# Projections and scores on one ring of four PSUM banks

## The chip, the core and the metric

The kernel runs on one core of a Trainium2 chip. TensorE (PE in the profile) multiplies matrices into PSUM, VectorE (DVE) and ScalarE (ACT) work on vectors and read PSUM, GpSimd (POOL) works on vectors, and SyncE (SP) starts most transfers. Each engine runs its own instructions in order and waits for others by semaphores. PSUM has eight banks here, each 128 partitions by 512 floats. The metric is the device time of one execution in microseconds; lower is better.

## The reference

A recommender with attention over a user's history: 512 users, 200 history rows each, 128 features projected to 64.

```
cand = candidate @ Wi + bi
hist = history @ Wi + bi
hidden = relu((cand @ Wq)[:, None, :] + hist @ Wk)
scores = where(position < length, hidden @ Wv, -1e9)
attn = softmax(scores, axis=1)
interest = sum over positions of attn * hist
avg = sum over positions of hist * mask / length
x = concat(interest, cand, avg), then three layers of relu(batchnorm(x @ W + b)), then sigmoid(x @ Wo + bo)
```

## The kernel before

The 512 users are two halves of 256, which stand on partitions 0 to 63 and 64 to 127. Two users of each half make a pair of columns; a **quad** is two such columns, 400 positions wide, and fills one PSUM bank of 128 x 400 floats. A **unit** is two quads, and there are 64 units and 128 quads. The program is written by hand: the order on each engine is the order of the loops in its block, and a wait is an explicit `wait_ge` on a semaphore.

A quad goes through these steps. `project(g)` (line 422) multiplies history by `Wi` into a bank of `hist_ps`, in two halves: `half_project(g, 0)` and then the second half of the quad before, `half_project(g - 1, 1)`, each four matmuls of 64 x 400. On VectorE `masked_sum(g)` (line 573) reads that bank twice, once for each column, masks by length, writes `kept` in SBUF and adds up `hist_sum`; each of the two counts `masked_summed` up by one. `keys(unit)` (line 435) multiplies `kept` by `Wk` into the two banks of `key_ps`, one set for all units, and ScalarE's `relu(unit)` (line 315) reads those with four operations into `hidden` and counts `relu_done`; the next unit's keys wait for all four.

Four units make a superblock. For each, `score(j)` (line 449) multiplies `hidden` by `Wv` into the one bank `score_ps`; VectorE takes the `maximum(j)`, ScalarE the exponent, VectorE inverts the sum, and GpSimd's `split(j)` makes `parts`. Eight units behind the projections, `spread_attn(unit)` (line 461) multiplies `parts` out into the two banks of `attn_ps`, and VectorE's `attended_sum(unit)` (line 583) multiplies those with `kept` and adds; the next spread waits until the four products of the one before are done. The last superblocks are shorter (two units each), and small dense layers (`mlp_stage`) follow, in PSUM banks that are free by then.

On TensorE a unit is project, keys (of the unit two before), project, spread (of the unit eight before), and in every fourth unit a score behind that. On VectorE it is sum, sum, four attended products, and in every fourth unit a maximum and a little later an inversion. In unit 3 VectorE also makes one reciprocal of all lengths (line 637), and in unit 60 the first part of the averages (`mean`, line 609).

The bank of a projection is set by `g % HIST_BANKS`, three in rotation, and the wait for it stands in `project` (lines 428 and 429):

```
wait(pe, masked_summed, 2 * (g - HIST_BANKS + 1))
half_project(g, 0)
```

So quad g waits until the sums of quad g - 3 are done. A score waits for the maximum of the score before (line 453). History is loaded by SyncE unit by unit into six slots of SBUF; a slot is free when its unit is projected.

Of the kernel before, what the change touches and what calls it, by code (L numbers as in the profile page):

```python
# [24 lines left out]
UNIT_PAIRS = 4  # L25
HIST_BANKS = 3
FIRST_HALVED = 2
# [10 lines left out]
SCORE_AT = SB_UNITS + KEY_LAG  # L38
SCORED_IN = {SB_START[j] + SCORE_AT: j for j in range(LAST - 1)}

WARMUPS = 8
# [21 lines left out]
def build(nc, hist_dram, cand_dram, params_dram, lens_dram, out_dram):  # L63
    with ExitStack() as ctx:
# [15 lines left out]
        def key_weights(h):  # L80
# [53 lines left out]
        z1 = hist_ps[:, 0:2, 0:HALF]  # L134
        z2, z3, z4 = (bank.rearrange("p (h n) -> p h n", h=2)
                      for bank in (hist_ps[0:HID2, 2, :], hist_ps[0:HID3, 2, :], score_ps[0:1, :]))

# [8 lines left out]
        def key_banks(unit):  # L146
            return hist_ps[:, 0:2, :] if unit == UNITS - 1 else key_ps

# [165 lines left out]
        def _(act):  # L314
# [46 lines left out]
            act.wait_ge(cand_product, 1)  # L361
            act.activation(cand[:, :], score_ps[:, 0:HALF], ACT.Identity, bias=param("bi")).then_inc(cand_ready, 1)
            act.wait_ge(query_ready, 1)
# [19 lines left out]
        def _(pe):  # L383
            def keep_busy():
                pe.matmul(score_ps[:, 0:QCOLS], warmup[:, 0:128], warmup[:, :], start=True, stop=True)  # L385

            def queries():
# [12 lines left out]
                for h in range(2):  # L400
                    product = pe.matmul(score_ps[64 * h:64 * h + 64, 0:HALF], param("wi"),
                                        candT[:, h, :, :].rearrange("f g v -> f (g v)"), start=True, stop=True)
                product.then_inc(cand_product, 1)

            def whole_project(g):
                pe.wait_ge((first_quad_landed, batch_landed[0])[g], 16)
                for h in range(2):
                    product = pe.matmul(hist_ps[64 * h:64 * h + 64, g, 0:QCOLS], param("wi"),
                                        history[:, 0, h, 2 * g:2 * g + 2, :].rearrange("f p s -> f (p s)"),
                                        start=True, stop=True)  # L410
                product.then_inc(hist_ready, 1)

            def half_project(g, half):
                unit, at = divmod(g, 2)
                rows = slice(64 * half, 64 * half + 64)
                for h in range(2):
                    product = pe.matmul(hist_ps[64 * h:64 * h + 64, g % HIST_BANKS, 0:QCOLS], param("wi", rows),  # L417
                                        history[rows, unit % LOAD_SLOTS, h, 2 * at:2 * at + 2, :].rearrange("f p s -> f (p s)"),
                                        start=(half == 0), stop=(half == 1), skip_group_check=True)
                product.then_inc((half_projected, hist_ready)[half], 1)  # L420

            def project(g):
# [26 lines left out]
            def score(j):  # L449
                start, end = SB_START[j], SB_START[j + 1]  # L450
                pe.wait_ge(relu_done, UNIT_PAIRS * end)

                wait(pe, max_ready, j)
                for k in range(end - start):
                    for c in range(4):
                        quad = (2 * (start + k) + c // 2) % HID_SLOTS
                        product = pe.matmul(score_ps[32 * c:32 * c + 32, 0:SEQ], wv_rows[:, c % 2, k, :],  # L457
                                            hidden[:, quad, c % 2, :], start=(k == 0), stop=(start + k == end - 1))
# [21 lines left out]
            def mlp_stage(n, stage):  # L480
# [14 lines left out]
                if stage == 1:  # L495
# [28 lines left out]
            for unit in range(UNITS):  # L524
# [47 lines left out]
        def _(dve):  # L572
            def masked_sum(g):
# [3 lines left out]
                for u in range(2):  # L577
                    col = 2 * g + u
                    dve.scalar_tensor_tensor(out=kept[:, g % KEPT_SLOTS, u, :], in0=item[:, :], scalar=pair_len[:, col:col + 1],  # L579
                                             in1=hist_ps[:, g % HIST_BANKS, u * SEQ:(u + 1) * SEQ], op0=ALU.is_lt, op1=ALU.mult,  # L580
                                             accum_out=hist_sum[:, col:col + 1]).then_inc(masked_summed, 1)
# [13 lines left out]
            def maximum(j):  # L595
# [4 lines left out]
                wait(dve, exp_done, j - 1)  # L600
                dve.tensor_tensor_reduce(scores[:, bank, :], score_ps[:, 0:SEQ], mask_bias[:, bank, :], -1.0, 3e38,  # L601
                                         ALU.add, ALU.min, neg_max[:, bank:bank + 1]).then_inc(max_ready, 1)
# [121 lines left out]
```

## Time and profile before

| | us |
|---|---|
| runs, median of 3 (lowest to highest) | 213.23 (212.33 to 213.26) |
| profiled execution | 213.45 |
| its span, first to last instruction | 211.4 |
| TensorE busy (share of the span) | 198.2 (94%) |
| VectorE busy | 176.3 (83%) |
| ScalarE busy | 105.7 (50%) |
| GpSimd busy | 68.7 (33%) |
| granted TensorE clock, mean over the span | 0.986 |

Busy time is an average over stages. A matmul's end is modelled and matmuls overlap, so the distance between starts says more than the busy share. In a timeline a row is a run of alike instructions: its start, its time, what it is and how many, and in brackets the idle time of the engine before it and what ended that.

### The profile page before, as it was taken

How to read it: one execution, taken by the hardware profiler on the slowest of the kernel's cores; microseconds unless marked ns; L12 is line 12 of the kernel's file. 1: busy time of each engine (PE TensorE's matmuls, PEld its weight loads, DVE VectorE, ACT ScalarE, POOL GpSimd, SP SyncE). 2: the span in 40 equal slices, each digit the busy share in tenths (PEclk: the TensorE clock that was granted, in tenths of full speed). 3: DMA queues.
4: the chain of work that ended last, by engine and by line, in shares of the span. 5: the costliest groups of instructions: out<-in, count | busy, mean ns of one | idle time of the engine just before them, and what ended most of it. 6: DMA issues, size and time to landing. Idle time of an engine off the chain costs nothing.

```text
span 211.4 us, 7330 instructions
## 1 busy us (share of the span) xinstructions
PE 198.2 (94%) x2628; PEld 93.1 (44%) x2628; DVE 176.3 (83%) x1083; ACT 105.7 (50%) x304; POOL 68.7 (33%) x124
## 2 busy tenths in 40 slices
PE   7798999999999999999999999999999999897764
PEld 3333444445454545454544545454545444452431
DVE  1457569898989999898989898999989898989950
ACT  2125555455555454555545555545455554455633
POOL 7900050462315060605042231506060504215800
PEclk9999999999999999999999999999999999999995
DMA  6999999797969789798979797988879793000000
GB/s 187 401 425 414 415 358 335 278 310 239 325 235 332 283 295 326 235 305 271 317 258 309 256 329 245 300 303 311 313 271 299 246 315 126 0 3 0 5 0 0
DMA packets 10229, 53.78 MB, mean 254 GB/s; under 512 B 1105, under 2 KB 2001, under 8 KB 10194
## 3 DMA queue, kind: packets, MB, share of 16 engines
q1 hardware_dynamic: 9906, 52.95, 71.4%
q8 instruction: 21, 0.34, 0.6%
q10 hardware_dynamic: 288, 0.37, 0.6%
q14 instruction: 14, 0.11, 0.2%
HBM read 53.32 MB, written 0.00 MB: 252 GB/s over the span
## 4 chain that ended last, share of the span: by engine, by line
PE 81%; DVE 7%; DMA 4%; issue 2%; ACT 2%; POOL 1%; SPq 1%; DVEq 0%; ACTq 0%; POOLq 0%
PE hist_ps L417 42%; PE key_ps L445 20%; PE score_ps L457 11%; PE attn_ps L475 6%; DMA history<-history_dram 4%; DVE scratch L592 3%; DVE kept L579 3%; PE score_ps L512 1%; DVE inv_len L637 1%; PE hist_ps L488 1%; PE hist_ps L504 1%; ACT hidden L323 1%; ACT x L339 1%; PE hist_ps L499 0%; ACT result L351 0%
## 5 line engine op out<-in xcount | busy, mean ns | idle before, releaser
L323 ACT ACTIVATE hidden<-key_ps,query 128x200 f32<-128x200 f32 x252 | 87.0, 428 | 64.2 <-PE key_ps L445 64.2
L417 PE MATMUL hist_ps<-history,params 64*64 64x400 f32 x1008 | 113.5, 506 | 3.3 <-DVE kept L579 1.9
L579 DVE SCALAR_TENSOR_TENSOR kept<-item,lens,hist_ps 128x200 f32<-128x200 f32 x256 | 95.0, 418 | 21.5 <-PE hist_ps L417 19.3
L592 DVE CUSTOM_DVE_ANT_0 scratch<-attn_ps,kept 128x200 f32<-128x200 f32 x240 | 73.1, 360 | 1.6 <-PE attn_ps L475 1.6
L417 PEld LDWEIGHTS hist_ps<-history,params 64*64 64x64 f32 x1008 | 39.1, 132 | 37.3 <-issue 34.9
L445 PE MATMUL key_ps<-kept,params 64*64 64x400 f32 x504 | 55.4, 502 | 0.0
L268 POOL TENSOR_SCALAR attn<-weights,inv_sum 128x200 f32<-128x200 f32 x17 | 7.3, 432 | 124.6 <-DVE inv_sum L607 124.6
L445 PEld LDWEIGHTS key_ps<-kept,params 64*64 64x64 f32 x504 | 18.2, 132 | 27.9 <-DVE kept L579 22.0
L457 PE MATMUL score_ps<-hidden,wv_rows 128*32 128x200 f32 x512 | 25.3, 336 | 1.5 <-ACT hidden L323 1.5
L475 PEld LDWEIGHTS attn_ps<-parts,spread 64*64 64x64 bf16 x480 | 13.9, 106 | 27.4 <-POOL parts L281 10.4
L475 PE MATMUL attn_ps<-parts,spread 64*64 64x200 bf16 x480 | 22.2, 249 | 0.8 <-POOL parts L281 0.7
L592 DVE DVE_READ_ACCUMULATOR2_ANT attended<- 128x1 f32 x256 | 21.0, 82 | 0.0
L579 DVE DVE_READ_ACCUMULATOR kept<-item,lens,hist_ps 128x1 f32 x256 | 21.0, 82 | 0.0
L331 ACT ACTIVATE weights<-scores,neg_max 128x200 f32<-128x200 f32 x17 | 7.8, 462 | 25.6 <-DVE neg_max L601 25.6
L457 PEld LDWEIGHTS score_ps<-hidden,wv_rows 128*32 128x32 f32 x512 | 14.8, 109 | 8.4 <-issue 2.7
L260 POOL TENSOR_SCALAR mask_bias<-item,lens 128x200 f32<-128x200 f32 x17 | 16.3, 961 | 1.6
L273 POOL TENSOR_TENSOR rest<-attn,part_a 128x200 f32<-128x200 f32 x17 | 9.6, 565 | 1.4
L281 POOL TENSOR_TENSOR parts<-rest,part_b 128x200 bf16<-128x200 f32 x17 | 9.6, 565 | 1.4
L270 POOL TENSOR_SCALAR part_a<-weights,inv_sum,params 128x200 bf16<-128x200 f32 x17 | 8.5, 501 | 0.0
L275 POOL TENSOR_SCALAR part_b<-rest,params 128x200 bf16<-128x200 f32 x17 | 7.3, 432 | 1.7
L601 DVE CUSTOM_DVE_ANT_0 scores<-score_ps,mask_bias 128x200 f32<-128x200 f32 x17 | 6.1, 361 | 0.7 <-PE score_ps L457 0.7
L385 PE MATMUL score_ps<-warmup 128*128 128x400 bf16 x14 | 4.2, 451 | 1.1 <-DVE warmup L618 1.1
(69 smaller groups left out, 59.9 us busy)
## 6 DMA issues: line engine op xcount, KB each, us to landing
history<-history_dram SPq DMA_DIRECT2D x63, 800.0 KB, 5.3
history<-history_dram SPq DMA_DIRECT2D x2, 400.0 KB, 5.2
candT<-candidates_dram SPq DMA_DIRECT2D x1, 256.0 KB, 6.2
params<-parameters_dram SPq DMA_DIRECT2D x1, 248.5 KB, 12.4
params<-parameters_dram ACTq DMA_DIRECT2D x1, 226.5 KB, 2.7
lens_raw<-lengths_dram ACTq DMA_DIRECT2D x1, 136.5 KB, 4.0
probability<-result SPq DMA_DIRECT2D x1, 2.0 KB
```

The lines of the kernel that those rows point to most:

```text
L260: pool.tensor_scalar(mask_bias[:, j % 2, :], item[:, :], row_len[:, j:j + 1], MASKED, ALU.is_ge, ALU.mult).then_inc(mask_ready, 1)
L270: pool.tensor_scalar(part_a[:, :], weights[:, bank, :], inv_sum[:, bank:bank + 1], param("keep1"), ALU.mult, ALU.mult).then_inc(split_step ...
L273: pool.tensor_tensor(rest[:, :], attn[:, :], part_a[:, :], ALU.subtract).then_inc(split_steps, 1)
L281: pool.tensor_tensor(parts[:, bank, :], rest[:, :], part_b[:, :], ALU.subtract).then_inc(parts_ready, 1)
L323: act.activation(hidden[:, g % HID_SLOTS, v, :], banks[:, v, at * SEQ:(at + 1) * SEQ], ACT.Relu, bias=query[:, 2 * g + v:2 * g + v + 1]).t ...
L331: act.activation(weights[:, bank, :], scores[:, bank, :], ACT.Exp, bias=neg_max[:, bank:bank + 1], scale=-1.0, accum_out=weight_sum[:, ban ...
L417: product = pe.matmul(hist_ps[64 * h:64 * h + 64, g % HIST_BANKS, 0:QCOLS], param("wi", rows), history[rows, unit % LOAD_SLOTS, h, 2 * at: ...
L445: product = pe.matmul(banks[64 * j:64 * j + 64, h ^ j, 0:QCOLS], key_weights(h), kept[64 * h:64 * h + 64, first:first + 2, h ^ j, :], star ...
L457: product = pe.matmul(score_ps[32 * c:32 * c + 32, 0:SEQ], wv_rows[:, c % 2, k, :], hidden[:, quad, c % 2, :], start=(k == 0), stop=(start ...
L475: product = pe.matmul(banks[64 * h:64 * h + 64, at, v * SEQ:(v + 1) * SEQ], spread[rows, TILE_ROWS * v + 2 * k + h, :], parts[rows, j % 2, :],
L579: dve.scalar_tensor_tensor(out=kept[:, g % KEPT_SLOTS, u, :], in0=item[:, :], scalar=pair_len[:, col:col + 1], in1=hist_ps[:, g % HIST_BAN ...
L592: dve.tensor_tensor_reduce(scratch[:, at, v, :], banks[:, at, v * SEQ:(v + 1) * SEQ], kept[:, q % KEPT_SLOTS, v, :], 1.0, 0.0, ALU.mult, A ...
```

## The change

`hist_ps` (three banks) and `score_ps` (one) become `ring_ps` with four banks. A table, `RING`, lists all takers of a bank in the order in which TensorE writes them: the two quads of each unit, and a score where one follows. A taker's bank is its place in the table modulo four, and it waits for the reader of the taker four places before: a quad for its two masked sums, a score for its maximum. The total of eight banks stays: `key_ps` and `attn_ps` have two each.

Three things follow from the score bank's end. The warm-up matmuls and the candidate's product go to `key_ps`, so the wait for the candidate's copy moves from the first score to the first keys. The small layers at the end use the ring's banks of the last two quads and the last two scores, and the second layer waits for the maximum of the score whose bank it takes. The keys of the last unit use the banks of the last two quads, as they did.

```diff
-HIST_BANKS = 3
+RING_BANKS = 4
...
+def ring_order():
+
+    for unit in range(UNITS):
+        yield "quad", 2 * unit
+        yield "quad", 2 * unit + 1
+        if unit in SCORED_IN:
+            yield "score", SCORED_IN[unit]
+    yield "score", LAST - 1
+    yield "score", LAST
+
+
+RING = tuple(ring_order())
+RING_AT = {taker: at for at, taker in enumerate(RING)}
...
-        hist_ps = psum("hist_ps", [128, HIST_BANKS, 512])
+        ring_ps = psum("ring_ps", [128, RING_BANKS, 512])
         key_ps = psum("key_ps", [128, 2, 512])
-        score_ps = psum("score_ps", [128, 512])
...
+        def ring_bank(kind, n):
+            return ring_ps[:, RING_AT[kind, n] % RING_BANKS, :]
...
+            def wait_bank(kind, n):
+                at = RING_AT[kind, n] - RING_BANKS
+                if at >= 0:
+                    before, m = RING[at]
+                    if before == "quad":
+                        pe.wait_ge(masked_summed, 2 * (m + 1))
+                    else:
+                        pe.wait_ge(max_ready, m + 1)
...
                 if g < QUADS:
-                    wait(pe, masked_summed, 2 * (g - HIST_BANKS + 1))
+                    wait_bank("quad", g)
                     half_project(g, 0)
...
-                wait(pe, max_ready, j)
+                wait_bank("score", j)
...
                 if stage == 2:
+                    pe.wait_ge(max_ready, SUPERBLOCKS - 1)
                     pe.wait_ge(x1_ready, n + 1)
...
                     project(2 * unit)
+                    if unit == KEY_LAG:
+                        pe.wait_ge(cand_ready, 1)
                     if unit >= KEY_LAG:
                         keys(unit - KEY_LAG)
...
                     if unit == SCORE_AT:
                         pe.wait_ge(wv_ready, 1)
-                        pe.wait_ge(cand_ready, 1)
```

Every engine has the same instructions in the same order as before; only waits and banks differ. TensorE's first projections in halves show it, up to the first keys (`half_project` is line 417 before and 444 after, `keys` 445 and 472). Before:

```order
L417 MATMUL hist_ps<-history,params 64x400 [waits batch_landed1]
L417 MATMUL hist_ps<-history,params 64x400
L417 MATMUL hist_ps<-history,params 64x400 [waits masked_summed]
L417 MATMUL hist_ps<-history,params 64x400
L417 MATMUL hist_ps<-history,params 64x400 [waits half_projected]
L417 MATMUL hist_ps<-history,params 64x400
L417 MATMUL hist_ps<-history,params 64x400 [waits masked_summed,batch_landed2]
L417 MATMUL hist_ps<-history,params 64x400
L417 MATMUL hist_ps<-history,params 64x400 [waits half_projected]
L417 MATMUL hist_ps<-history,params 64x400
L445 MATMUL key_ps<-kept,params 64x400 [waits masked_summed]
L445 MATMUL key_ps<-kept,params 64x400 x3
```

The same stretch after:

```order
L444 MATMUL ring_ps<-history,params 64x400 [waits batch_landed1]
L444 MATMUL ring_ps<-history,params 64x400 x3
L444 MATMUL ring_ps<-history,params 64x400 [waits half_projected]
L444 MATMUL ring_ps<-history,params 64x400
L444 MATMUL ring_ps<-history,params 64x400 [waits masked_summed,batch_landed2]
L444 MATMUL ring_ps<-history,params 64x400
L444 MATMUL ring_ps<-history,params 64x400 [waits half_projected]
L444 MATMUL ring_ps<-history,params 64x400
L472 MATMUL key_ps<-kept,params 64x400 [waits masked_summed,cand_ready]
L472 MATMUL key_ps<-kept,params 64x400 x3
```

Quad 3 no longer waits for a sum, since the fourth bank has had no taker yet, and the first keys wait for the candidate's copy as well.

## Rows read from the trace of the kernel before

**Rows 1.** The page, busy time by engine: us, share of the span, instructions.
```profile
PE 198.2 (94%) x2628; PEld 93.1 (44%) x2628; DVE 176.3 (83%) x1083; ACT 105.7 (50%) x304; POOL 68.7 (33%) x124
```
**Rows 2.** By windows: length, busy PE, PEld, DVE, ACT, POOL, granted clock, DMA.
```profile
24.91:173.81 148.90, 147.39 (x2076) 70.26 (x2072) 136.52 (x856) 79.16 (x236) 47.21 (x86) 1.00 0.86 294
```
**Rows 3.** Timeline of TensorE, first and last of 14 scores: start, us, instructions.
```profile
24.91 1.57 PE L457 MATMUL score_ps<-hidden,wv_rows 128*32 128x200 f32 x32
...
173.81 1.56 PE L457 MATMUL score_ps<-hidden,wv_rows 128*32 128x200 f32 x32
```
**Rows 4.** Timeline of TensorE, one block from score to score.
```profile
105.06 1.57 PE L457 MATMUL score_ps<-hidden,wv_rows 128*32 128x200 f32 x32
...
108.63 0.35 PE L475 MATMUL attn_ps<-parts,spread 64*64 64x200 bf16 x8
108.80 0.95 PE L417 MATMUL hist_ps<-history,params 64*64 64x400 f32 x8
109.73 0.90 PE L445 MATMUL key_ps<-kept,params 64*64 64x400 f32 x8
...
111.31 0.37 PE L475 MATMUL attn_ps<-parts,spread 64*64 64x200 bf16 x8
111.65 0.90 PE L417 MATMUL hist_ps<-history,params 64*64 64x400 f32 x8
112.35 0.88 PE L445 MATMUL key_ps<-kept,params 64*64 64x400 f32 x8
...
113.69 0.38 PE L475 MATMUL attn_ps<-parts,spread 64*64 64x200 bf16 x8
114.17 0.90 PE L417 MATMUL hist_ps<-history,params 64*64 64x400 f32 x8
114.87 0.88 PE L445 MATMUL key_ps<-kept,params 64*64 64x400 f32 x8
...
116.21 0.38 PE L475 MATMUL attn_ps<-parts,spread 64*64 64x200 bf16 x8
116.52 1.57 PE L457 MATMUL score_ps<-hidden,wv_rows 128*32 128x200 f32 x32
```
**Rows 5.** Timeline of VectorE in that block: sums of quads and attended sums.
```profile
108.90 0.42 DVE L579 SCALAR_TENSOR_TENSOR kept<-item,lens,hist_ps 128x200 f32<-128x200 f32 x1 [0.49 <-PE hist_ps L417]
...
111.43 0.08 DVE L579 DVE_READ_ACCUMULATOR kept<-item,lens,hist_ps 128x1 f32 x1
...
113.95 0.08 DVE L579 DVE_READ_ACCUMULATOR kept<-item,lens,hist_ps 128x1 f32 x1
...
115.82 0.08 DVE L592 DVE_READ_ACCUMULATOR2_ANT attended<- 128x1 f32 x1
```
**Rows 6.** Timeline of GpSimd in that block, the last step of the split.
```profile
110.69 0.56 POOL L281 TENSOR_TENSOR parts<-rest,part_b 128x200 bf16<-128x200 f32 x1
```
**Rows 7.** Timeline of ScalarE in that block: the reads of the keys.
```profile
108.20 1.38 ACT L323 ACTIVATE hidden<-key_ps,query 128x200 f32<-128x200 f32 x4 [0.36 <-PE key_ps L445]
110.69 1.38 ACT L323 ACTIVATE hidden<-key_ps,query 128x200 f32<-128x200 f32 x4 [1.10 <-PE key_ps L445]
113.29 1.38 ACT L323 ACTIVATE hidden<-key_ps,query 128x200 f32<-128x200 f32 x4 [1.22 <-PE key_ps L445]
```
**Rows 8.** Timelines of ScalarE and TensorE around the reciprocal of the lengths.
```profile
18.85 1.38 ACT L323 ACTIVATE hidden<-key_ps,query 128x200 f32<-128x200 f32 x4 [1.11 <-PE key_ps L445]
...
20.25 0.90 PE L417 MATMUL hist_ps<-history,params 64*64 64x400 f32 x8 [0.78 <-DVE kept L579]
20.94 0.88 PE L445 MATMUL key_ps<-kept,params 64*64 64x400 f32 x8
```
**Rows 9.** Timelines of TensorE and VectorE in the block behind 173.81.
```profile
183.72 0.90 PE L417 MATMUL hist_ps<-history,params 64*64 64x400 f32 x8 [0.91 <-DVE kept L579]
...
185.33 0.08 DVE L592 DVE_READ_ACCUMULATOR2_ANT attended<- 128x1 f32 x1
...
186.07 1.57 PE L457 MATMUL score_ps<-hidden,wv_rows 128*32 128x200 f32 x32
```

More of the change, by code:

```diff
@@ L126, in build @@
         result = sb("result", [1, 2, HALF])
-        hist_ps = psum("hist_ps", [128, HIST_BANKS, 512])
+        ring_ps = psum("ring_ps", [128, RING_BANKS, 512])
         key_ps = psum("key_ps", [128, 2, 512])
-        score_ps = psum("score_ps", [128, 512])
         attn_ps = psum("attn_ps", [128, 2, 512])
         w1 = param("w1").rearrange("p (c n) -> p c n", c=3)
-        z1 = hist_ps[:, 0:2, 0:HALF]
+        def ring_bank(kind, n):
+            return ring_ps[:, RING_AT[kind, n] % RING_BANKS, :]
+        z1_banks = RING_AT["quad", QUADS - 2] % RING_BANKS
+        z1 = ring_ps[:, z1_banks:z1_banks + 2, 0:HALF]
         z2, z3, z4 = (bank.rearrange("p (h n) -> p h n", h=2)
-                      for bank in (hist_ps[0:HID2, 2, :], hist_ps[0:HID3, 2, :], score_ps[0:1, :]))
+                      for bank in (ring_bank("score", LAST - 1)[0:HID2], ring_bank("score", LAST - 1)[0:HID3],
+                                   ring_bank("score", LAST)[0:1]))
         def superblock(unit):
@@ L146, in key_banks @@
         def key_banks(unit):
-            return hist_ps[:, 0:2, :] if unit == UNITS - 1 else key_ps
+            return ring_ps[:, z1_banks:z1_banks + 2, :] if unit == UNITS - 1 else key_ps
         warmup_cleared = sem("warmup_cleared")
@@ L361, in _ @@
             act.wait_ge(cand_product, 1)
-            act.activation(cand[:, :], score_ps[:, 0:HALF], ACT.Identity, bias=param("bi")).then_inc(cand_ready, 1)
+            act.activation(cand[:, :], key_ps[:, 0, 0:HALF], ACT.Identity, bias=param("bi")).then_inc(cand_ready, 1)
             act.wait_ge(query_ready, 1)
@@ L384, in keep_busy @@
             def keep_busy():
-                pe.matmul(score_ps[:, 0:QCOLS], warmup[:, 0:128], warmup[:, :], start=True, stop=True)
+                pe.matmul(key_ps[:, 1, 0:QCOLS], warmup[:, 0:128], warmup[:, :], start=True, stop=True)
             def queries():
@@ L400, in queries @@
                 for h in range(2):
-                    product = pe.matmul(score_ps[64 * h:64 * h + 64, 0:HALF], param("wi"),
+                    product = pe.matmul(key_ps[64 * h:64 * h + 64, 0, 0:HALF], param("wi"),
                                         candT[:, h, :, :].rearrange("f g v -> f (g v)"), start=True, stop=True)
@@ L407, in whole_project @@
                 for h in range(2):
-                    product = pe.matmul(hist_ps[64 * h:64 * h + 64, g, 0:QCOLS], param("wi"),
+                    product = pe.matmul(ring_bank("quad", g)[64 * h:64 * h + 64, 0:QCOLS], param("wi"),
                                         history[:, 0, h, 2 * g:2 * g + 2, :].rearrange("f p s -> f (p s)"),
@@ L416, in half_project @@
                 for h in range(2):
-                    product = pe.matmul(hist_ps[64 * h:64 * h + 64, g % HIST_BANKS, 0:QCOLS], param("wi", rows),
+                    product = pe.matmul(ring_bank("quad", g)[64 * h:64 * h + 64, 0:QCOLS], param("wi", rows),
                                         history[rows, unit % LOAD_SLOTS, h, 2 * at:2 * at + 2, :].rearrange("f p s -> f (p s)"),
@@ L451, in score @@
                 pe.wait_ge(relu_done, UNIT_PAIRS * end)
-                wait(pe, max_ready, j)
+                wait_bank("score", j)
+                bank = ring_bank("score", j)
                 for k in range(end - start):
@@ L456, in score @@
                         quad = (2 * (start + k) + c // 2) % HID_SLOTS
-                        product = pe.matmul(score_ps[32 * c:32 * c + 32, 0:SEQ], wv_rows[:, c % 2, k, :],
+                        product = pe.matmul(bank[32 * c:32 * c + 32, 0:SEQ], wv_rows[:, c % 2, k, :],
                                             hidden[:, quad, c % 2, :], start=(k == 0), stop=(start + k == end - 1))
@@ L579, in masked_sum @@
                     dve.scalar_tensor_tensor(out=kept[:, g % KEPT_SLOTS, u, :], in0=item[:, :], scalar=pair_len[:, col:col + 1],
-                                             in1=hist_ps[:, g % HIST_BANKS, u * SEQ:(u + 1) * SEQ], op0=ALU.is_lt, op1=ALU.mult,
+                                             in1=ring_bank("quad", g)[:, u * SEQ:(u + 1) * SEQ], op0=ALU.is_lt, op1=ALU.mult,
                                              accum_out=hist_sum[:, col:col + 1]).then_inc(masked_summed, 1)
@@ L600, in maximum @@
                 wait(dve, exp_done, j - 1)
-                dve.tensor_tensor_reduce(scores[:, bank, :], score_ps[:, 0:SEQ], mask_bias[:, bank, :], -1.0, 3e38,
+                dve.tensor_tensor_reduce(scores[:, bank, :], ring_bank("score", j)[:, 0:SEQ], mask_bias[:, bank, :], -1.0, 3e38,
                                          ALU.add, ALU.min, neg_max[:, bank:bank + 1]).then_inc(max_ready, 1)
```

## The prediction

> **What bounds the kernel now.** The page comes first: TensorE is busy 94% of the span [rows 1]. Taken at its word, that leaves a change of PSUM banks nothing to win. The view by windows says the same of the long middle, from the score product at 24.91 us to the one at 173.81: TensorE is busy 147.39 of 148.90 us at a granted clock of 1.00, and VectorE 136.52 [rows 2]. But the ends of matmuls are modelled, so a stall inside a group counts as busy. The third view, TensorE's timeline, goes by starts, and there the stalls can be read.
>
> The middle is 13 blocks of four units, each from one score product to the next; the first begins at 24.91 and the last ends at 173.81 [rows 3], 148.90 / 13 = 11.45 us each. Inside a unit TensorE projects, makes keys, projects, and spreads weights. The block from 105.06 to 116.52 [rows 4] has its undisturbed prices in its own rows: from the spread at 108.63 to the projection behind it 0.17; from the keys at 112.35 to the spread at 113.69, keys and one projection, 1.34. Against these:
> - keys at 109.73, projection, spread at 111.31: 1.58, so 0.24 too long;
> - spread at 111.31 to projection at 111.65: 0.34, so 0.17 too long;
> - spread at 113.69 to projection at 114.17: 0.48, so 0.31 too long;
> - projection at 108.80 to keys at 109.73: 0.93 against 0.70 for the same step at 111.65 to 112.35, so 0.23 too long.
>
> What ended each is read on the other engines. The sum of quad 71 ends on VectorE at 111.43 + 0.08 = 111.51, and the projection of quad 74, which needs that bank, begins at 111.65; the sum of quad 73 ends at 113.95 + 0.08 = 114.03, and quad 76 begins at 114.17 [rows 4, 5]. So the second and third stalls, 0.48 us a block, are waits for a projection bank. The fourth is the key banks: keys wait until ScalarE has read the keys before. The first ends with GpSimd's parts at 110.69 + 0.56 = 111.25, 0.06 before the spread [rows 6].
>
> **The change part by part.** No instruction is added, dropped or moved; what changes is which earlier work a projection or a score waits for.
>
> *Projections.* Before, quad g waits for the sums of quad g - 3. In the ring it waits for the fourth taker back. Eight quads and one score take banks in each block, so the first three quads behind a score still wait for quad g - 3, the fourth waits for the score's maximum, and the last four for quad g - 4. Counted in the block shown (quads 68 and 69 just before its score), quad 74 is the fifth behind the score and quad 76 the seventh: both stalled projections are among those that gain a bank. Quad 74 then waits for quad 70 and quad 76 for quad 72, whose sums lie about one and two steps further back on VectorE. Both waits go, and the question is what is late next.
>
> Times from the block's start, new against old. Up to the spread at 6.25 nothing changes: its parts come from a chain that starts with the score. The projection follows at 6.25 + 0.17 = 6.42 (before 6.59), its second half and the keys could start at 7.12. But keys need ScalarE to be done with the ones before: keys start at 4.67, ScalarE's four operations run from 110.69 for 1.38, which is 5.63 to 7.01 here, and keys begin 0.15 behind such an end (108.20 + 1.38 = 109.58, keys at 109.73) [rows 4, 7]. So keys at 7.16 (before 7.29). The next loop of the same kind: keys at 112.35, ScalarE done at 113.29 + 1.38 = 114.67 [rows 7], 2.32 later, and 0.15 for the wait, so the next keys come at 7.16 + 2.47 = 9.63. TensorE would reach them at 7.16 + 1.34 + 0.17 + 0.67 = 9.34 (a projection being half of 1.34), so the key banks are what is late: 9.63 against 9.81 before. From there to the spread 1.34, at 10.97, and from the spread to the score 0.31 as now (116.21 to 116.52): 11.28 against 11.46. **Gain 0.18 us a block**, out of 0.48 us of bank waits; the key banks take the rest back.
>
> VectorE bounds this from the other side. It has a gap of 0.49 before the sum at 108.90 [rows 5], and that start hangs on the projection behind the score, so its work in the block keeps its place relative to the score. The last spread needs the attended sums that end at 115.82 + 0.08 = 115.90, that is 10.84, and 0.06 for the wait as behind the parts [rows 6]: 10.90, just below 10.97. So no block can gain more than 0.18 + 0.07 = 0.25 without a faster VectorE. The low end I put at half, 0.09, if the two loops on the key banks run a little longer than now. I take the worked 0.18, as both loops are rows of this block: 13 x 0.18 = 2.34 (1.2 to 3.3).
>
> *The third unit.* At 20.25 a projection shows an idle of 0.78 for VectorE [rows 8], which is held by one long reciprocal. That is quad 10, before any score, so it waits for quad 6 in the ring and the wait goes. Next are its keys, at 20.94 now: they need ScalarE's end, 18.85 + 1.38 = 20.23 [rows 8], so 20.38. They also need the sum that now releases the projection at 20.25, so they cannot come before that. Gain 20.94 - 20.38 = 0.56 (bounds: half of it, and 0.69 for keys at 20.25).
>
> *The block behind 173.81.* VectorE there makes the first part of the averages, and the projection at 183.72 shows 0.91 of idle [rows 9]. It is again the seventh quad behind a score, so it no longer waits. But the spread before the next score needs attended sums that end at 185.33 + 0.08 = 185.41, and VectorE does not get faster: with 0.06 the spread starts at 185.47, against 186.07 - 0.31 = 185.76 now. TensorE is there in time: the keys need the sum that now releases 183.72, and keys and a projection from there end at 185.06. Gain 0.29 (bounds: half of it, and 0.36 with the 0.07 of a block). Behind that score the chain runs through maxima, parts and the small layers, whose order and waits are as before; it only starts earlier.
>
> *Edits costed at nothing.* The score now waits for the sums of the quad four takers back. For the score at 116.52 that is quad 74, summed by 114.87 at the latest (114.03 and two more sums of 0.42 [rows 5]), 1.5 before the score's new start at 116.34. The candidate product goes to a key bank, and the first keys wait until ScalarE has copied it: the copy stands ahead of ScalarE's first relu, with five half projections on TensorE in between. The new wait ahead of the second layer asks for a maximum that the first layer's activation, behind that maximum's exponent on ScalarE, already implies. Each costs nothing while that cover stands; the price of the first without it is a rival below.
>
> **Sum.** 0.56 + 2.34 + 0.29 = 3.19 us. The profiled execution took 213.45 us, its span 211.4 and 2.05 around it, so its like would take 210.3. The three runs have a median of 213.23, 0.22 less, and that is the number to be matched: 213.23 - 3.19 = 210.0. The bounds added up give a gain of 1.6 to 4.3, so 208.9 to 211.6.
>
> **A rule weighed.** The stalls repeat in every block. The Trainium skill's page "Perfetto Trace Analysis", section "Optimization Strategy", says that a gap that repeats on the engine that should be saturated can mean that SBUF or PSUM has too few buffers for the next tile. Here that holds of 0.48 us a block [rows 4, 5]; the other stalls end on ScalarE and GpSimd, which no ring of projection banks reaches. What it would give taken whole is the first rival.
>
> **The rivals.**
> - *All of it comes through.* Every bank wait goes and nothing is late behind it: 13 x 0.48 + 0.78 + 0.91 = 7.9, so 205.3. For it: the rule above. Against it: at 109.73, 112.35 and 114.87 keys begin only 0.15, 0.28 and 0.20 behind ScalarE's end, already now [rows 4, 7]. Chance 0.04.
> - *Half of it.* The key loop stretches with the earlier keys (ScalarE and VectorE then read PSUM at other moments), or the tail gives its part back: a gain of 1.1 to 1.6, 211.6 to 212.1. Chance 0.08.
> - *Nothing comes through.* VectorE sets the block: 136.52 of 148.90 busy [rows 2] is close. Then earlier projections only wait in their banks: 212.8 to 213.3. Against it: the gaps in VectorE's row that the late projections cause [rows 5]. Chance 0.10.
> - *Slower: the score waits in the ring.* A score had a bank of its own and now stands behind a quad's sums with TensorE's queue behind it. It decides when VectorE comes to those sums over 1.5 us later than now, for instance behind one more unit's round of 2.52 (111.51 to 114.03 [rows 5]): then 2.52 - 1.5 = 1.0 a block, 13 us, 226. Against it: those sums are bound by projections that come earlier, not later. Chance 0.04.
>
> **How the numbers follow.** My own case has 0.74. Faster by over 0.5% (1.07 us, about what a measurement of this kernel can tell from no change) means below 212.2: my case, the half and the whole, 0.74 + 0.08 + 0.04 = 0.86. Within 0.5%: 0.10. Slower: 0.04. The likeliest case spans 208.9 to 211.6; with the half gain the range reaches 212.0, and what it leaves out is the whole gain, no gain and the slower case, 0.18.
>
> **What would show it.** Right: blocks of about 11.28 us from score to score; projections that begin 0.17 behind the second and third spread; keys that begin 0.15 behind the end of ScalarE's four operations in three of four units; the 0.78 and 0.91 gone from TensorE's idle, and more of ScalarE's relus ending waits for keys. Wrong: blocks still at 11.45 with keys later behind ScalarE's end, or with VectorE without a gap behind the score (nothing came through); blocks near 10.9 (the key loop is shorter than I read it); a score that starts well behind its spread (the ring's wait).

## The result: 1% faster, with a smaller gain per block than predicted

The changed kernel takes 210.69 us (median of four runs, 210.09 to 210.84), the kernel before beside it 212.78 (four runs, 212.13 to 213.26). The ratio is 0.9899, its 95% interval 0.986 to 0.9937: a gain of 2.1 us, between 1.3 and 3.0. The prediction was 210.0 with a gain of 3.19, in a range of 208.9 to 212.0.

The profiled execution after spans 208.8 us against 211.4. Cut at the starts of the score products, and of the first keys, the two traces compare like this (from unrounded starts):

| stretch | before | after | gain | predicted |
|---|---|---|---|---|
| start to first keys | 12.90 | 12.56 | 0.34 | 0 |
| first keys to first score (holds the third unit) | 12.02 | 11.47 | 0.55 | 0.56 |
| 13 blocks, first to 14th score | 148.90 | 147.09 | 1.81 | 2.34 |
| 14th score to 15th (holds the averages) | 12.26 | 11.96 | 0.30 | 0.29 |
| 15th score to the end | 25.35 | 25.72 | -0.37 | 0 |

The first and the last line cancel. The first is when the first history rows land: TensorE's idle for them is 0.9 us after and 1.2 before, and over the twelve traces of this document the first keys start anywhere between 12.0 and 13.5. The last is TensorE's clock, below. The three terms of the sum come to 2.66 in place of 3.19, and all of the 0.53 is missing in the blocks. The medians differ by 2.1 only; where the other half microsecond lies no trace shows, and it is inside the interval. The time came out only 0.7 above 210.0, though 1.1 of the gain is missing, because the kernel before ran 0.45 faster beside it than the 213.23 that the forecast started from; that part is luck.

The page's busy times and the windows view (with the columns of [rows 1, 2], to which they answer) hardly show the gain.

```profile
PE 198.3 (95%) x2628; PEld 91.5 (44%) x2628; DVE 175.7 (84%) x1083; ACT 105.9 (51%) x304; POOL 68.8 (33%) x124
```

```profile
24.04:171.13 147.09, 146.98 (x2077) 68.65 (x2073) 135.86 (x854) 79.34 (x236) 47.26 (x86) 1.00 0.86 300
```

TensorE is "busy" for 146.98 of 147.09 us, and still some 0.7 us in each block is waiting, as the starts show: 0.23 and 0.25 in front of keys, 0.21 in front of the first spread. TensorE's timeline of one block, which answers to [rows 4] (line 444 is the projection, 472 the keys, 503 the spread, 485 the score product):

```profile
106.97 0.95 PE L444 MATMUL ring_ps<-history,params 64*64 64x400 f32 x8
107.90 0.90 PE L472 MATMUL key_ps<-kept,params 64*64 64x400 f32 x8
108.59 0.88 PE L444 MATMUL ring_ps<-history,params 64*64 64x400 f32 x8
109.47 0.37 PE L503 MATMUL attn_ps<-parts,spread 64*64 64x200 bf16 x8
109.67 0.84 PE L444 MATMUL ring_ps<-history,params 64*64 64x400 f32 x8
110.39 0.90 PE L472 MATMUL key_ps<-kept,params 64*64 64x400 f32 x8
111.08 0.88 PE L444 MATMUL ring_ps<-history,params 64*64 64x400 f32 x8
111.75 0.38 PE L503 MATMUL attn_ps<-parts,spread 64*64 64x200 bf16 x8
111.92 0.98 PE L444 MATMUL ring_ps<-history,params 64*64 64x400 f32 x8
112.87 0.90 PE L472 MATMUL key_ps<-kept,params 64*64 64x400 f32 x8
113.56 0.88 PE L444 MATMUL ring_ps<-history,params 64*64 64x400 f32 x8
114.24 0.38 PE L503 MATMUL attn_ps<-parts,spread 64*64 64x200 bf16 x8
114.55 0.71 PE L485 MATMUL ring_ps<-hidden,wv_rows 128*32 128x200 f32 x12
```

Two stalls of [rows 4] are gone: the next projection follows the second spread by 109.67 - 109.47 = 0.20 (0.34 before) and the third by 111.92 - 111.75 = 0.17 (0.48 before). In exchange the last keys are late: from the projection at 111.92 to the keys at 112.87 it takes 0.95 (0.70 before, from 114.17 to 114.87). What they wait for is on ScalarE, whose timeline answers to [rows 7]:

```profile
108.86 1.38 ACT L341 ACTIVATE hidden<-key_ps,query 128x200 f32<-128x200 f32 x4 [1.10 <-PE key_ps L472]
111.34 1.38 ACT L341 ACTIVATE hidden<-key_ps,query 128x200 f32<-128x200 f32 x4 [1.10 <-PE key_ps L472]
```

The second ends at 112.72, and the keys begin 0.15 behind it; the first ends at 110.24, and keys begin at 110.39. Keys and ScalarE's four reads of them now hand the two key banks back and forth in three of four units: keys at 107.90, 110.39 and 112.87, 2.49 and 2.48 apart.

The profile's list of waits does not say so. It puts the waits of the key products' weights (PEld; us in all, times, longest) down to VectorE's sums, the other thing that keys wait for:

```profile
PEld key_ps L472 <- DVE kept L609: 28.9, 47, 0.9
```

But the sum that the keys at 112.87 need ended on VectorE at 112.11 + 0.08 = 112.19, 0.68 before them. And the run with keys by bank below keeps the wait for the sums as it is, and there the same entry falls to 2.2 us.

TensorE's timeline of the third unit (it answers to [rows 8]) and of the stretch behind the 14th score (to [rows 9]); the idle of 0.78 is gone, and the third unit's keys at 20.05 come 0.15 behind ScalarE's end at 18.52 + 1.38 = 19.90, as predicted. That of 0.91 left 0.16 in front of keys, for VectorE's sum, and 0.26 in front of a spread, for its attended sums:

```profile
18.25 1.82 PE L444 MATMUL ring_ps<-history,params 64*64 64x400 f32 x16
20.05 0.90 PE L472 MATMUL key_ps<-kept,params 64*64 64x400 f32 x8
...
180.96 0.90 PE L472 MATMUL key_ps<-kept,params 64*64 64x400 f32 x8 [0.16 <-DVE kept L609]
181.68 0.85 PE L444 MATMUL ring_ps<-history,params 64*64 64x400 f32 x8
182.79 0.37 PE L503 MATMUL attn_ps<-parts,spread 64*64 64x200 bf16 x8 [0.26 <-DVE attended L622]
183.09 1.23 PE L485 MATMUL ring_ps<-hidden,wv_rows 128*32 128x200 f32 x24
```

### The profile page after: what moved, and what is told of

Read it like the earlier page. It is cut to its first block, busy times and chain, and to the rows that moved or that the text cites. A ratio compares the mean times of both kernels' runs of the same rounds, so it can differ in the third digit from the quotient of the medians.

```text
span 208.8 us, 7333 instructions
## 1 busy us (share of the span) xinstructions
PE 198.3 (95%) x2628; PEld 91.5 (44%) x2628; DVE 175.7 (84%) x1083; ACT 105.9 (51%) x304; POOL 68.8 (33%) x124
## 4 chain that ended last, share of the span: by engine, by line
PE 84%; DVE 5%; DMA 4%; ACT 2%; issue 2%; POOL 1%; SPq 1%; DVEq 0%; ACTq 0%; POOLq 0%
PE ring_ps L444 41%; PE key_ps L472 22%; PE ring_ps L485 11%; PE attn_ps L503 6%; DMA history<-history_dram 4%; DVE scratch L622 3%; DVE kept L609 2%; PE ring_ps L541 1%; PE ring_ps L516 1%; PE ring_ps L533 1%; ACT hidden L341 1%; PE ring_ps L527 1%; ACT x L357 1%; ACT result L369 0%; SPq L235 0%
## 5 line engine op out<-in xcount | busy, mean ns | idle before, releaser
L444 PE MATMUL ring_ps<-history,params 64*64 64x400 f32 x1008 | 113.2, 503 | 0.2
L609 DVE SCALAR_TENSOR_TENSOR kept<-item,lens,ring_ps 128x200 f32<-128x200 f32 x256 | 94.4, 419 | 19.2 <-PE ring_ps L444 17.3
L472 PE MATMUL key_ps<-kept,params 64*64 64x400 f32 x504 | 56.0, 512 | 0.2 <-DVE kept L609 0.2
L444 PEld LDWEIGHTS ring_ps<-history,params 64*64 64x64 f32 x1008 | 41.1, 132 | 28.9 <-issue 26.1
L472 PEld LDWEIGHTS key_ps<-kept,params 64*64 64x64 f32 x504 | 16.0, 131 | 34.8 <-DVE kept L609 28.9
L485 PE MATMUL ring_ps<-hidden,wv_rows 128*32 128x200 f32 x512 | 25.3, 336 | 1.5 <-ACT hidden L341 1.5
L609 DVE DVE_READ_ACCUMULATOR kept<-item,lens,ring_ps 128x1 f32 x256 | 21.2, 83 | 0.0
L485 PEld LDWEIGHTS ring_ps<-hidden,wv_rows 128*32 128x32 f32 x512 | 14.8, 109 | 8.4 <-issue 2.6
L631 DVE CUSTOM_DVE_ANT_0 scores<-ring_ps,mask_bias 128x200 f32<-128x200 f32 x17 | 6.2, 362 | 0.7 <-PE ring_ps L485 0.7
L403 PE MATMUL key_ps<-warmup 128*128 128x400 bf16 x14 | 4.2, 451 | 1.1 <-DVE warmup L648 1.1
```

Of the source, the lines that this page charges most:

```text
L444: product = pe.matmul(ring_bank("quad", g)[64 * h:64 * h + 64, 0:QCOLS], param("wi", rows), history[rows, unit % LOAD_SLOTS, h, 2 * at:2 * ...
L472: product = pe.matmul(banks[64 * j:64 * j + 64, h ^ j, 0:QCOLS], key_weights(h), kept[64 * h:64 * h + 64, first:first + 2, h ^ j, :], star ...
L485: product = pe.matmul(bank[32 * c:32 * c + 32, 0:SEQ], wv_rows[:, c % 2, k, :], hidden[:, quad, c % 2, :], start=(k == 0), stop=(start + k ...
```

## The experiments

The theory: the gain is two bank waits a block and two single ones (in the third unit and in the stretch with the averages), and the handover of the key banks takes most of it back. The rivals: the layout of the banks itself did something; VectorE bounds the block already; TensorE's own work does. Below, the four stretches of the table above, as read from the score products' starts of each trace.

| kernel | first keys to first score | mean of 13 blocks | 14th to 15th score | 15th score to end |
|---|---|---|---|---|
| before | 12.02 | 11.454 | 12.26 | 25.35 |
| changed | 11.47 | 11.315 | 11.96 | 25.72 |
| old waits, new banks | 12.02 | 11.456 | 12.27 | 25.50 |
| two waits gone | 12.02 | 11.339 | 11.95 | 25.49 |
| ring, keys by bank | 10.99 | 11.151 | 11.96 | 25.47 |
| before, keys by bank | 11.76 | 11.443 | 12.26 | 25.59 |
| ring, short attended | 11.48 | 11.318 | 11.32 | 23.45 |
| ring, keys by bank, short attended | 11.00 | 11.151 | 11.14 | 23.86 |
| ring, keys by bank, short parts | 11.06 | 11.149 | 11.97 | 24.7 |
| ring, keys by bank, both short | 10.99 | 10.996 | 11.02 | 23.9 |
| ring, filled tail | 11.47 | 11.308 | 11.95 | 24.50 |
| ring, keys by bank, filled tail | 10.99 | 11.154 | 11.95 | 24.59 |

**The new banks with the old waits.**

```diff
                 if g < QUADS:
                     wait_bank("quad", g)
+                    wait(pe, masked_summed, 2 * (g - 2))
                     half_project(g, 0)
```

> The ring of four banks stays, but every projection also waits for the sums of quad g - 3, as in the kernel before. Theory (the gain is the two bank waits in each block that the fourth bank takes away): blocks from score to score of 11.45 to 11.46 us again, spreads followed by 0.34 and 0.48 to the next projection, the early stall at quad 10 back (0.56 at the first score), the time within 0.3% of the kernel before. Rival (the gain comes from the score no longer having a bank of its own, or from where banks lie): blocks of 11.31 as in the changed kernel, time about 1% below before.

213.14 us against 213.14 of the kernel before, ratio 0.9995 (0.9971 to 1.0018). All the stalls are back, here the second and third spread of a block on TensorE's timeline, with 0.34 and 0.48 behind them as in [rows 4]:

```profile
112.00 0.37 PE L504 MATMUL attn_ps<-parts,spread 64*64 64x200 bf16 x8
112.34 0.90 PE L444 MATMUL ring_ps<-history,params 64*64 64x400 f32 x8
...
114.38 0.38 PE L504 MATMUL attn_ps<-parts,spread 64*64 64x200 bf16 x8
114.86 0.90 PE L444 MATMUL ring_ps<-history,params 64*64 64x400 f32 x8
```

The other banks, the moved candidate wait and the score's new wait are worth nothing that this ratio can tell; the gain is in the waits of projections.

**Only the fifth and seventh quad behind a score by the ring.** All others keep the old wait as well.

```diff
                     wait_bank("quad", g)
+                    at_score = RING_AT["quad", g] - max((RING_AT["score", j] for j in range(LAST - 1)
+                                                         if RING_AT["score", j] < RING_AT["quad", g]), default=0)
+                    if g < 14 or at_score not in (5, 7):
+                        wait(pe, masked_summed, 2 * (g - 2))
```

> As the run before, but the fifth and the seventh quad behind each score wait by the ring alone; all others, the early ones among them, keep the wait for quad g - 3. Theory (only those two waits ended last): blocks of 11.31 us as in the changed kernel, and the first score about 0.55 us later than there, since quad 10 waits for the reciprocal again; profiled span about 0.5 us above the changed kernel's 208.8. Rival (the gain is spread over all eight quads of a block): blocks between 11.35 and 11.45.

One run: 211.51. Eleven of 13 blocks take 11.31 or 11.32, as in the changed kernel, so these two waits carry the whole gain of those. The first and the third take 11.47 and 11.46; why is open. From the first keys to the first score it takes 12.02 as before, and the idle of 0.78 for VectorE is back in front of the same projection: among the early waits kept here, quad 10's is what the third unit's 0.55 hangs on.

**Keys handed over a bank at a time.** The key products are issued bank by bank, each waits for ScalarE's two reads of its own bank, and ScalarE reads a bank's two pieces, one of each quad, as soon as that bank is full. TensorE's side of the edit:

```diff
-                if unit < UNITS - 1:
-                    wait(pe, relu_done, 4 * unit)
...
-                for j in range(2):
-                    for h in range(2):
...
-                product.then_inc(key_ready, 1)
+                for v in range(2):
+                    if 0 < unit < UNITS - 1:
+                        pe.wait_ge(relu_done, 4 * (unit - 1) + 2 * (v + 1))
+                    for j in range(2):
+                        h = j ^ v
...
+                    product.then_inc(key_ready, 1)
```

> The changed kernel with the keys handed over by bank: two matmuls into the first key bank, two into the second, each pair with its own count to ScalarE, which reads the first bank's two pieces first; each pair waits only for the two reads of its own bank. Theory (what is late after the change is the loop of keys and ScalarE's four reads): that wait goes, the next in line is VectorE's attended sums at 10.85 of the block, blocks of 11.17 to 11.22 us, 1.2 to 1.8 us below the changed kernel. Rival (VectorE already sets the changed kernel's blocks): blocks stay at 11.31 and the time at the changed kernel's. Rival (the split costs TensorE more than the wait): keys take more than 0.69 and blocks grow.

207.98 us (207.23 to 208.41), ratio 0.9758 (0.9717 to 0.9799), and blocks of 11.15. That is more than expected: the blocks are just below 11.17 to 11.22, and the time is 2.7 below the changed kernel in place of 1.2 to 1.8, of which 2.13 is in the blocks and 0.48 ahead of the first score. So the key banks were what came late in the changed kernel, and VectorE did not bound its blocks at 11.31. On TensorE's timeline the keys now begin 0.68 behind their projection:

```profile
110.34 0.95 PE L443 MATMUL ring_ps<-history,params 64*64 64x400 f32 x8
111.02 1.08 PE L472 MATMUL key_ps<-kept,params 64*64 64x400 f32 x8
111.69 1.08 PE L443 MATMUL ring_ps<-history,params 64*64 64x400 f32 x8
112.57 0.37 PE L503 MATMUL attn_ps<-parts,spread 64*64 64x200 bf16 x8
```

From keys to spread it takes 1.55, 0.21 more than the undisturbed 1.34 of [rows 4]. VectorE's timeline of this kernel names what the spread waits for, the last attended sum, over at 112.44 + 0.08 = 112.52:

```profile
112.44 0.08 DVE L622 DVE_READ_ACCUMULATOR2_ANT attended<- 128x1 f32 x1
```

**The same on the kernel before.**

> The kernel before (three projection banks, a score bank) with the keys handed over by bank as in the split-keys run. Theory (in the kernel before the projection banks end last, and the key loop only stands right behind them): blocks stay within 0.03 of 11.46 us, and only the first units, where the key loop is what waits, may gain some tenths: span 210.8 to 211.4. Rival (the key loop was the bound all along, and the ring was not needed): blocks of 11.15 to 11.3 here too.

One run: 212.99, with a median of 212.99 for the kernel before; blocks of 11.443 against 11.454. This cure needs the other: without the ring's bank the projections still come 0.34 and 0.48 behind their spreads. Where keys do start sooner (0.67 behind a projection in place of 0.93, from 108.10 to 108.77), the spread behind them waits for the parts all the same, at 110.61, 6.24 behind the score.

```profile
110.61 0.37 PE L475 MATMUL attn_ps<-parts,spread 64*64 64x200 bf16 x8
110.95 0.90 PE L416 MATMUL hist_ps<-history,params 64*64 64x400 f32 x8
...
112.99 0.38 PE L475 MATMUL attn_ps<-parts,spread 64*64 64x200 bf16 x8
113.47 0.90 PE L416 MATMUL hist_ps<-history,params 64*64 64x400 f32 x8
```

**Half of the attended products, on the changed kernel.**

```diff
-                    dve.tensor_tensor_reduce(scratch[:, at, v, :], banks[:, at, v * SEQ:(v + 1) * SEQ], kept[:, q % KEPT_SLOTS, v, :],
+                    dve.tensor_tensor_reduce(scratch[:, at, v, 0:100], banks[:, at, v * SEQ:v * SEQ + 100], kept[:, q % KEPT_SLOTS, v, 0:100],
```

> The changed kernel with VectorE's attended products taken over the first 100 of the 200 positions, so the attended sums are partial; about 0.1 us less for each of four products a unit, 1.6 us a block. Theory (the key loop bounds the changed kernel): blocks stay within 0.03 of 11.31 us, with longer gaps on VectorE. Rival (VectorE bounds it): blocks shrink by some tenths, toward 11.0 or below.

One run: 207.53. The blocks stay at 11.318, so VectorE does not set them. The time goes where VectorE does set the end: 0.64 between the 14th and 15th score, and 2.3 behind that.

**Half of the attended products with keys by bank.**

> Ring and split keys, and VectorE's attended products over the first 100 of 200 positions (partial sums). Theory (with the keys split, VectorE's attended sums are what ends last before the score): now the shorter products count, blocks of 10.90 to 10.97 us against 11.15 with whole products, while they changed nothing without the split. Rival (TensorE's own work is the bound after the split): blocks stay at 11.15.

One run: 205.34, and the blocks stay at 11.151, the number of the rival. The expectation of 10.90 to 10.97 failed. I had taken VectorE for the only thing left at 11.15. The traces show a second wait beside it. TensorE's timeline of this kernel, then GpSimd's:

```profile
101.45 1.57 PE L485 MATMUL ring_ps<-hidden,wv_rows 128*32 128x200 f32 x32
...
107.69 0.37 PE L503 MATMUL attn_ps<-parts,spread 64*64 64x200 bf16 x8
...
112.08 0.58 PE L503 MATMUL attn_ps<-parts,spread 64*64 64x200 bf16 x8
112.59 0.72 PE L485 MATMUL ring_ps<-hidden,wv_rows 128*32 128x200 f32 x12
```

```profile
107.07 0.57 POOL L299 TENSOR_TENSOR parts<-rest,part_b 128x200 bf16<-128x200 f32 x1
```

The parts end at 107.64 and the spread begins at 107.69, 6.24 behind its score at 101.45; in the blocks of all kernels so far, from the third on, it is 6.23 to 6.27. From there TensorE, whose starts then show no stall, needs 4.39 to the last spread, and 0.51 from that to the score product where it was 0.31.

**Shorter parts.** Two more kernels put this new reading at risk: four of GpSimd's five steps over half of the columns, with full and with halved attended products.

```diff
+                cols = slice(0, SEQ if j == 0 else 100)
...
-                pool.tensor_tensor(rest[:, :], attn[:, :], part_a[:, :], ALU.subtract).then_inc(split_steps, 1)
+                pool.tensor_tensor(rest[:, cols], attn[:, cols], part_a[:, cols], ALU.subtract).then_inc(split_steps, 1)
```

> The changed kernel with its keys handed over a bank at a time, and in addition the first four of GpSimd's five steps of a split (attn, part_a, rest, part_b) over 100 of 200 columns from the second superblock on: the parts are those of wrong weights, the work is less, some 0.8 us earlier parts a block. Theory (in the kernel with keys handed over by bank a block of 11.15 is set by GpSimd's parts, which the spread waits for at 6.23 behind the score): the wait goes, and what is late next is the last attended sums, since VectorE has its full work: blocks between 10.95 and 11.12. Rival (TensorE's own work sets 11.15 and the wait for parts is hidden): 11.13 to 11.17, with the projections or keys behind the spread waiting instead.

> The same, and the attended products over 100 of 200 positions as well (both shorten work and give other values). Theory (parts set the block where VectorE has room): the spread comes at about 5.75 in place of 6.23 behind the score and the block goes from 11.15 to 10.65 to 10.85. Rival (TensorE's own work): 11.13 to 11.17 as with short attended products alone.

One run each: 207.15 and 203.15 (the kernel before beside them 211.92). With shorter parts alone the block stays at 11.15, just above the expected 10.95 to 11.12 and inside the rival's 11.13 to 11.17 (TensorE's own work). The starts speak against the rival: the first spread comes 5.91 behind the score in place of 6.24, and the last waits again for VectorE, until 112.27 + 0.08 = 112.35. VectorE's timeline and TensorE's:

```profile
112.27 0.08 DVE L623 DVE_READ_ACCUMULATOR2_ANT attended<- 128x1 f32 x1
```

```profile
101.55 1.57 PE L486 MATMUL ring_ps<-hidden,wv_rows 128*32 128x200 f32 x32
...
107.46 0.37 PE L504 MATMUL attn_ps<-parts,spread 64*64 64x200 bf16 x6
...
112.41 0.37 PE L504 MATMUL attn_ps<-parts,spread 64*64 64x200 bf16 x8
```

With both shortened the block falls to 10.98 (10.97 to 11.00 from the second block on; the first takes 11.19). So with keys by bank two waits bound the block at the same 11.15, the parts for the first spread, with TensorE's unbroken work behind it, and VectorE's attended sums for the last; shortening one alone shows nothing. TensorE's timeline with both shortened:

```profile
100.34 1.57 PE L486 MATMUL ring_ps<-hidden,wv_rows 128*32 128x200 f32 x32
...
106.15 0.44 PE L504 MATMUL attn_ps<-parts,spread 64*64 64x200 bf16 x6
...
110.54 0.25 PE L504 MATMUL attn_ps<-parts,spread 64*64 64x200 bf16 x1
...
111.31 0.89 PE L486 MATMUL ring_ps<-hidden,wv_rows 128*32 128x200 f32 x16
```

The fall is 0.17, less than the expected 0.30 to 0.50: the first spread comes 0.43 sooner, at 5.81, but the way from it to the score takes 5.16 in place of 4.90. The last spread's first product again begins 4.39 behind the first spread, so the 0.26 lies behind that: 0.77 to the score product where it was 0.51. TensorE's rows there are broken up (the last spread in groups of 1, 1 and 6 among projections); what takes the 0.26 is open, and no run separates its causes.

**The last layers with TensorE kept busy.** Eight matmuls on zeros, six behind the third layer of the first columns and two behind the first layer of the last ones.

```diff
             mlp_stage(0, 3)
+            fill(6)
             mlp_stage(1, 1)
+            fill(2)
             mlp_stage(1, 2)
```

> The changed kernel with eight matmuls on zeros in the small layers at the end, six where TensorE waits 1.4 us for the last attended sums and two behind them; they write a ring bank that is free. Theory (the end got 0.36 us longer because the granted clock fell before the last small layers and not behind the first of them): the clock stays at its upper level to the end of the small layers, the last layer's matmuls of 1.70 us halve, 0.7 to 1.3 us below the changed kernel. Rival (the end is set by ScalarE and transfers, and the filler stands in the way): no gain, or up to 0.5 us longer.

209.74 us (209.39 to 209.98), ratio 0.9847 (0.98 to 0.9894). By the medians' ratios that is 0.005, some 1.1 us, below the changed kernel; the two intervals overlap, and the tail's 24.50 against 25.35 to 25.72 in the six full-work kernels without filler carries the reading. The next kernel repeats it, with 24.59. TensorE's timeline, first of the changed kernel, then of this one (line 408 is the filler, 541 and 546 the output layer):

```profile
202.16 0.63 PE L527 MATMUL ring_ps<-attended,params 64*128 64x24 f32 x4 [1.42 <-DVE attended L622]
...
203.78 1.70 PE L541 MATMUL ring_ps<-x,params 32*1 32x464 f32 x2
```

```profile
200.43 1.19 PE L408 MATMUL ring_ps<-warmup 128*128 128x400 bf16 x6
201.91 0.41 PE L532 MATMUL ring_ps<-attended,params 64*128 64x24 f32 x4 [0.30 <-DVE attended L629]
202.25 0.51 PE L408 MATMUL ring_ps<-warmup 128*128 128x400 bf16 x2
...
203.18 0.93 PE L546 MATMUL ring_ps<-x,params 32*1 32x464 f32 x2
```

The output layer's two matmuls take 0.93 in place of 1.70, and the granted clock behind that is shown at the end.

**Keys by bank and the filled tail.**

> Ring, split keys and the filler at the end together. Theory (three separate places): blocks of 11.15 us and the end of the filler run, 206.7 to 207.4 us. Rival (they meet somewhere): not below the split-keys run's 208.0.

206.85 us (206.52 to 207.16), ratio 0.9707 (0.9667 to 0.9748): the fastest of the kernels that do the whole work, and faster than both of the comparison. Its runs lie wholly below those with keys by bank alone (207.23 to 208.41).

## Why the prediction was right, and where it missed

- *The two bank waits of a block are what the change removes.* Right: with the old waits the gain is gone, with these two alone the blocks are those of the changed kernel (11 of 13).
- *The key loop takes most of it back, and keys come 0.15 behind ScalarE's end.* Right in kind: 107.90, 110.39 and 112.87 are such starts, and handing over by bank frees the block. With the loop cured 0.16 more comes through, not the whole 0.34, since the parts and the attended sums stand at 11.15. The profile's list of waits names VectorE's sums and not ScalarE, so the last sign that I gave for being right is not in it.
- *The size of a block's gain, 0.18.* This is the step that failed. Measured are 11.454 - 11.315 = 0.139: 0.041 less a block and 0.53 less over 13, which is all that the three terms lack. I took 1.34 from keys to spread from a place where the keys had not waited ([rows 4], 112.35 to 113.69). Keys that start on a wait just released take 0.69 to the projection behind them and not 0.67 (107.90 to 108.59, 112.87 to 113.56, against 0.67 for keys that did not wait), and 112.87 to 114.24 is 1.37. That is 0.03, and the block comes to 11.31 and not 11.28. The block that I read had the right price in it: the keys at 109.73 had waited, and the projection behind them begins at 110.42, 0.69 later. The rest is that the one block I read took 11.46 where the mean is 11.454. The first projection came 0.20 and not 0.17 behind its spread, which the key loop hid.
- *The third unit, 0.56, and the stretch with the averages, 0.29.* Measured 0.55 and 0.30. In the first the keys wait for ScalarE, in the second the spread for the attended sums, both as worked out.
- *VectorE's floor of a block.* I put the last spread at 10.90 at the earliest; with keys by bank it came at 112.57 - 101.73 = 10.84, so the floor is 11.14 and not 11.21. That it lay just under the key loop's own time was right. The prediction kept the first spread at 6.25, which is right, but did not work out that the parts so set a second floor at the same height; it had no effect on this change.
- *Behind the 15th score it only starts earlier.* In the profiled executions it took 0.37 longer. Six kernels whose tail is the same work gave 25.35 to 25.72 there; the kernel before is the lowest, the changed one the highest. It goes with the moment at which the clock falls (last section), and both layouts of the banks stand on either side, so it is a spread between executions. It moves the compared spans (2.62), not the three terms.
- *The edits costed at nothing.* Right: with old waits and all of these edits the ratio is 0.9995.

The Trainium skill's page "Perfetto Trace Analysis", section "Optimization Strategy", says that a repeating gap can mean too few buffers. The trace agrees as to the cause: two of the gaps were that. What the buffer brought was 0.14 us of the 0.48 in those gaps.

## What to carry to other kernels

When a buffer wait goes, follow the same rows to the next resource that is handed back and forth, and price that loop from a place where it already waits: a start released by a wait has its own cost. Where two waits end at the same height, test them together, since curing either alone shows nothing (here, with keys by bank: shorter parts 0.00 a block, shorter attended sums 0.00, both 0.17). Where one wait hides behind another, the order matters: the ring without keys by bank brought 0.14 a block, keys by bank without the ring 0.01, both 0.30. TensorE's busy share is no measure of what is left where matmul ends are modelled; the starts are.

## What the runs showed of the hardware

*TensorE's clock fell in the last layers, and keeping it up was worth about a microsecond.* The windows view of the changed kernel, of the kernel before and of the filled tail, with the granted clock third from the end:

```profile
200.00:202.16 2.16, 0.74 (x3) 0.01 (x1) 2.10 (x16) 0.73 (x1) 0.00 (x0) 0.92 0.00 0
202.16:205.00 2.84, 2.20 (x8) 0.87 (x8) 0.00 (x0) 0.78 (x2) 0.00 (x0) 0.50 0.00 0
```

```profile
205.06:208.00 2.94, 2.39 (x8) 0.67 (x8) 0.00 (x0) 0.78 (x2) 0.00 (x0) 0.56 0.00 0
```

```profile
203.18:206.00 2.82, 1.37 (x8) 0.32 (x6) 0.00 (x0) 1.59 (x4) 0.00 (x0) 1.00 0.00 0
```

After, the clock is down to 0.50 (1.2 GHz, the lower of its two levels) when the last first-layer matmuls come at 202.16, behind 1.42 us in which TensorE stood idle; before, with the same idle, it fell only in the course of the stretch from 205.06. With the idle filled it stays at 1.00 in this stretch, and the tail takes 24.50; in the other filled kernel it is 1.00 up to the output layer at 200.30 and 0.77 from there to 203.00. When it falls differs from execution to execution: the last first-layer matmuls take 0.63 us here and 0.62 in the old banks with keys by bank, the two tails of 25.72 and 25.59, and 0.41 in the four of 25.35 to 25.50 (before, old waits, two waits gone, keys by bank).

*The score product came later behind its spread where TensorE had not waited shortly before.* The spread works on 64 x 64 tiles, the score product on 128 rows. In the changed kernel, where the last keys wait, it follows 0.31 behind the spread (114.24 to 114.55), with keys by bank, where the spread waits, 0.30 (112.57 to 112.87). With short attended products as well nothing waits for 4.39 us ahead of it, and it takes 0.51 (112.08 to 112.59). With short parts too, the same 4.39 lie ahead of it and it takes 0.77 from the spread's first product (110.54 to 111.31). So a part of the last wait taken away, about 0.2, comes back there. The Trainium skill's page "TensorEngine Tiling (Array Packing)", section "Key Properties", says that a change of the tiling mode drains the engine; the longer step fits that, if the matmuls of the four tiles have by then come out of step, but no run isolates it.
